# Layer 0 of a cross network contracted with plain float32 products in place of split ones

## What was changed

Layer 0 of groups 1 to 15 is contracted as that of group 0 is: one plain float32 product for each of the seven pieces, straight from `z` and the folded weights, which now lie in a buffer of their own. `zhi`, `zlo` (four buffers each), `w0hi`, `w0lo` and the instructions that fill them are gone. A pair product now waits for the contraction of the piece two before it (`z_used`), where it waited for the split of that piece. The lists of the other steps stay.

```diff
-NZ = 4
-ZHI_AFTER = ([1, 2, 4, 6, 9, 11, 13], [2, 3, 4, 6, 8, 9, 13])
-ZLO_AFTER = ([1, 2, 3, 4, 6, 8, 8], [2, 2, 3, 5, 6, 7, 8])
...
-        w0hi = sb("w0hi", [P, NJ * H], F32R)
-        w0lo = sb("w0lo", [P, NJ * H], F32R)
+        w0_sb = sb("w0_sb", [P, NJ * H])
...
-        zhi = sb("zhi", [P, NZ, GROWS], F32R)
-        zlo = sb("zlo", [P, NZ, GROWS], F32R)
...
-            def zhi_out(g, j):
-                act.wait_ge(z_done, g * NJ + (j + 1))
-                act.wait_ge(z_used, g * NJ + max(j - NZ + 1, 0))
-                n = NPAIR if j < NJ - 1 else LASTP
-                nc.scalar.activation(zhi[0:n, j % NZ, :], z[0:n, j % 2, :], ACT.Copy).then_inc(zhi_done, 1)
...
                 if not isinstance(g, int):
-                    dve.wait_ge(zlo_done, g * NJ + max(j - 1, 0))
+                    dve.wait_ge(z_used, g * NJ + max(j - 1, 0))
                 elif j >= 2:
                     dve.wait_ge(z_used, j - 1)
-                n = NPAIR if j < NJ - 1 else LASTP
+                n = NPAIR if j < NJ - 1 else NREST
                 nc.vector.tensor_tensor(z[0:n, j % 2, :], ring[0:n, b, :], a3[0:n, :], ALU.mult).then_inc(z_done, 1)
-
-            def zlo_out(g, j):
-                dve.wait_ge(zhi_done, g * NJ + (j + 1))
-
-                to, rows = (zlo, slice(0, P)) if j < NJ - 1 else (zhi, slice(COPIES[2], LASTP))
-                nc.vector.tensor_tensor(to[rows, j % NZ, :], z[rows, j % 2, :], zhi[rows, j % NZ, :].bitcast(F32),
-                                        ALU.subtract).then_inc(zlo_done, 1)
...
-            nc.vector.tensor_tensor(w0b_st[0:NPAIR, :], w0a_st[0:NPAIR, :], w0b_st[0:NPAIR, :], ALU.add).then_inc(w0_added, 1)
...
-            nc.vector.tensor_copy(w0hi[:, :], w0b_st).then_inc(w0_folded, 1)
...
-            nc.vector.tensor_tensor(w0lo[:, :], w0b_st, w0hi[:, :].bitcast(F32), ALU.subtract).then_inc(w0_folded, 1)
...
+            nc.vector.tensor_tensor(w0_sb[0:NPAIR, :], w0a_st[0:NPAIR, :], w0b_st[0:NPAIR, :], ALU.add).then_inc(w0_done, 1)
...
             def contract0(g, j):
                 if j == 0:
                     pe.wait_ge(clo_done, g * len(PIECES))
-                pe.wait_ge(zlo_done, g * NJ + (j + 1))
-                m = slice(j * H, (j + 1) * H)
-                if j == NJ - 1:
-                    nc.tensor.matmul(cur0_ps[:, :], w0hi[0:LASTP, m], zhi[0:LASTP, j % NZ, :],
-                                     start=False, stop=True).then_inc(z_used, 1)
-                    return
-                nc.tensor.matmul(cur0_ps[:, :], w0hi[:, m], zhi[:, j % NZ, :], start=(j == 0), stop=False)
-                nc.tensor.matmul(cur0_ps[:, :], w0lo[:, m], zhi[:, j % NZ, :], start=False, stop=False)
-                nc.tensor.matmul(cur0_ps[:, :], w0hi[:, m], zlo[:, j % NZ, :], start=False, stop=False).then_inc(z_used, 1)
+                pe.wait_ge(z_done, g * NJ + (j + 1))
+                n = NPAIR if j < NJ - 1 else NREST
+                nc.tensor.matmul(cur0_ps[:, :], w0_sb[0:n, j * H:(j + 1) * H], z[0:n, j % 2, :],
+                                 start=(j == 0), stop=(j == NJ - 1)).then_inc(z_used, 1)
```

More of the change, by code:

```diff
@@ L224, in build @@
         consts_done = sem("consts_done")
-        w0_added = sem("w0_added")
-        w0_folded = sem("w0_folded")
         w0_done = sem("w0_done")
@@ L241, in build @@
         z_done = sem("z_done")
-        zhi_done = sem("zhi_done")
-        zlo_done = sem("zlo_done")
         z_used = sem("z_used")
@@ L315, in _ @@
                 sp.dma_start(idx[:, :], ids[bass.ts(turn, P), :]).then_inc(idx_in, 16)
-            sp.wait_ge(zlo_done, NG * NJ)
+            sp.wait_ge(z_used, NG * NJ)
             sp.wait_ge(xs_done, NG)
@@ L498, in body @@
                             a3_out(g + 1, bank(("A",), turns))
-                        for j, x in enumerate(ZHI_AFTER[turns]):
-                            if x == at:
-                                zhi_out(g + 1, j)
                         if at == XR_STAGE_AFTER[turns]:
@@ L513, in _ @@
             act.sem_inc(s_done, START)
-            act.sem_inc(zhi_done, NJ)
             act.dma_start(w1_stage.rearrange("p (f m) -> p f m", m=H),
@@ L630, in body @@
                                 pair_product(g + 1, j, bank(("B", j), turns))
-                            if ZLO_AFTER[turns][j] == at:
-                                zlo_out(g + 1, j)
                         for i in range(len(PIECES)):
@@ L638, in body @@
                     halve(t, s)
-            dve.sem_inc(zlo_done, NJ)
             dve.wait_ge(const_in, 16)
@@ L646, in _ @@
             dve.wait_ge(w0_in, 32)
-            nc.vector.tensor_tensor(w0b_st[0:NPAIR, :], w0a_st[0:NPAIR, :], w0b_st[0:NPAIR, :], ALU.add).then_inc(w0_added, 1)
-            dve.wait_ge(w0_added, 1)
-            nc.vector.tensor_copy(w0hi[:, :], w0b_st).then_inc(w0_folded, 1)
-            dve.wait_ge(w0_folded, 1)
-            nc.vector.tensor_tensor(w0lo[:, :], w0b_st, w0hi[:, :].bitcast(F32), ALU.subtract).then_inc(w0_folded, 1)
-            dve.wait_ge(w0_folded, 2)
-            last_copy = (slice(COPIES[1], COPIES[1] + NREST), slice((NJ - 1) * H, NJ * H))
-            nc.vector.tensor_copy(w0hi[last_copy], w0lo[last_copy].bitcast(F32)).then_inc(w0_done, 1)
+            nc.vector.tensor_tensor(w0_sb[0:NPAIR, :], w0a_st[0:NPAIR, :], w0b_st[0:NPAIR, :], ALU.add).then_inc(w0_done, 1)
             dve.wait_ge(w1hi_done, 1)
@@ L737, in contract_first @@
                 n = P if j < NJ - 1 else NREST
-                nc.tensor.matmul(cur0_ps[:, :], w0b_st[0:n, j * H:(j + 1) * H], z[0:n, j % 2, :],
+                nc.tensor.matmul(cur0_ps[:, :], w0_sb[0:n, j * H:(j + 1) * H], z[0:n, j % 2, :],
                                  start=(j == 0), stop=(j == NJ - 1)).then_inc(z_used, 1)
```

## What the kernel has to compute

```python
e = jnp.stack([tbl_0[ids[:, 0]], ..., tbl_38[ids[:, 38]]], axis=1)   # 512 x 39 x 16
x0 = xk = e
for W in [f0, f1, f2]:                       # (39*39, 128), (128*39, 128), (128*39, 128)
    z = jnp.einsum('bfd,bgd->bfgd', x0, xk).reshape(b, f * g, d)
    cur = jnp.einsum('bpd,pm->bmd', z, W)
    outs.append(cur)
    xk = cur
z = jnp.sum(jnp.concatenate(outs, axis=1), axis=-1)      # 512 x 384
h = jnp.concatenate([z, dense_ctx], axis=1)
h = jnp.maximum(h @ W_top1 + b_top1, 0.0)
h = jnp.maximum(h @ W_top2 + b_top2, 0.0)
y = h @ W_top3
```

## The kernel as it stood

| | before |
|---|---|
| median of 3 runs | 759.24 us (758.68 to 767.88) |
| span of the profiled execution | 754.9 us |
| TensorE products (PE) | 672.4 us busy, 89% |
| TensorE weight loads (PEld) | 516.0 us, 68% |
| VectorE (DVE) | 577.4 us, 76% |
| ScalarE (ACT) | 531.8 us, 70% |
| GpSimd (POOL) | 503.1 us, 67% |
| granted TensorE clock | 0.9 or more of full speed in 39 of the 40 slices |

### One profiled run, no edit

One profiled execution on the slowest core, in us unless ns is written; L12 is line 12 of the kernel. 1 busy time (PEld: TensorE's weight loads), 2 busy tenths in 40 slices (PEclk: granted clock), 3 DMA queues, 4 the chain that ended last, 5 costly groups with the idle time before them and its releaser, 6 DMA issues.

```text
span 754.9 us, 12906 instructions
## 1 busy us (share of the span) xinstructions
PE 672.4 (89%) x2843; PEld 516.0 (68%) x2843; DVE 577.4 (76%) x1452; ACT 531.8 (70%) x1799; POOL 503.1 (67%) x482
## 2 busy tenths in 40 slices
PE   0028999988998999998998999889999999999998
PEld 0024887766786878776786877667875788888863
DVE  2203999988897899999897999887970799999810
ACT  0202888886886888887887888867870788889912
POOL 7876488889568688987488888884360255555720
PEclk9999999999999999999999999998999999999999
DMA  9400000000000000000000000000000000002000
GB/s 264 99 7 7 3 3 3 2 4 4 1 3 5 3 3 2 3 2 3 0 3 6 3 3 2 3 2 0 1 1 0 2 0 0 0 0 74 1 1 0
DMA packets 10007, 9.90 MB, mean 13 GB/s; under 512 B 3650, under 2 KB 6658, under 8 KB 9955
## 3 DMA queue, kind: packets, MB, share of 16 engines
q1 hardware_dynamic: 3698, 5.55, 2.7%
q0 software_dynamic: 4992, 1.29, 1.6%
q10 hardware_dynamic: 1264, 2.56, 1.2%
HBM read 9.38 MB, written 0.00 MB: 12 GB/s over the span
## 4 chain that ended last, share of the span: by engine, by line
POOL 42%; PE 36%; issue 18%; DVE 1%; ACT 1%; DMA 1%; POOLq 1%; ACTq 0%; DVEq 0%
POOL e_sb L331 16%; POOL prod L353 8%; POOL prod L350 7%; PE ring L745 7%; PE ring L746 7%; PE ring L747 7%; POOL prod L355 5%; PE cur_ps L760 5%; POOL xbd L343 4%; PE ring L771 2%; POOL cur L357 2%; PE ring L754 2%; PE ring L718 1%; PE ring L865 1%; PE cur_ps L732 1%
## 5 line engine op out<-in xcount | busy, mean ns | idle before, releaser
L407 ACT ACTIVATE prod<-ring,xr 128x128 f32<-128x128 f32 x1472 | 418.4, 393 | 44.9 <-PE ring L747 42.6
L602 DVE SCALAR_TENSOR_TENSOR prod<-ring,xr,prod 128x128 f32<-128x128 f32 x1024 | 283.2, 342 | 58.1 <-ACT prod L407 49.9
L745 PE MATMUL ring<-w1hi,chi 128*128 128x512 f32 (+1 forms) x640 | 261.6, 409 | 2.0 <-DVE prod L602 1.1
L746 PE MATMUL ring<-w1lo,chi 128*128 128x512 f32 (+1 forms) x640 | 250.6, 391 | 0.0
L747 PE MATMUL ring<-w1hi,clo 128*128 128x512 f32 (+1 forms) x640 | 249.8, 390 | 0.0
L331 POOL DMA_INDIRECT e_sb<-tbl,idx x156 | 178.1, 1142 | 49.4 <-issue 39.7
L350 POOL TENSOR_TENSOR prod<-prod 128x512 f32<-128x512 f32 x64 | 91.5, 1430 | 150.9 <-DVE prod L613 150.9
L745 PEld LDWEIGHTS ring<-w1hi,chi 128*128 128x128 f32 x640 | 121.6, 190 | 40.6 <-ACT prod L407 4.1
L746 PEld LDWEIGHTS ring<-w1lo,chi 128*128 128x128 f32 x640 | 121.7, 190 | 26.3
L747 PEld LDWEIGHTS ring<-w1hi,clo 128*128 128x128 f32 x640 | 121.2, 189 | 26.4
L353 POOL TENSOR_TENSOR prod<-prod 128x512 f32<-128x512 f32 x64 | 90.9, 1420 | 8.6 <-POOL prod L350 7.0
(11 more groups left out here) (73 smaller groups left out, 581.4 us busy)
## 6 DMA issues: line engine op xcount, KB each, us to landing
e_sb<-tbl,idx POOLq DMA_INDIRECT x156, 2.6
xt<-w_top SPq DMA_DIRECT2D x1, 768.0 KB, 4.7
prod<-consts SPq DMA_DIRECT2D x1, 600.0 KB, 3.9
z<-w_top SPq DMA_DIRECT2D x1, 512.0 KB, 5.1
prod<-w0a SPq DMA_DIRECT2D x1, 448.0 KB, 7.4
prod<-w0b SPq DMA_DIRECT2D x1, 448.0 KB, 9.0
idx<-ids SPq DMA_DIRECT2D x4, 19.5 KB, 1.6
a<-w_top SPq DMA_DIRECT2D x1, 32.0 KB, 4.6
```

The source lines that it names most:

```text
L407: ins = nc.scalar.activation(prod[:, s % 2, FQ * k + i, :], ring[:, b, i * H:(i + 1) * H], ACT.Copy, scale=xr[:, s, f:f + 1])
L602: ins = nc.vector.scalar_tensor_tensor(out=v, in0=ring[:, b, i * H:(i + 1) * H], scalar=xr[:, s, f:f + 1], in1=v, op0=ALU.mult, op1=ALU.add)
L745: nc.tensor.matmul(o, chi[:, c], w1hi[:, w], start=True, stop=False)
L746: nc.tensor.matmul(o, chi[:, c], w1lo[:, w], start=False, stop=False)
```

## Expected

The prediction took TensorE to set the main loop's pace, closely followed by VectorE. It summed 759.2 + 23 (plain products) - 17 (waits recovered) + 4 (new buffer wait) to about 770 us, range 757 to 785.

## Measured

Run time went up by 0.78%.

The change makes the kernel a little slower: 764.13 us against 758.27 us (medians of 20 runs each), a ratio of 1.0078 with a 95% interval of 1.0061 to 1.0096, or 5.9 us.

The account below looks back on a forecast made before the run.

Parts of the forecast that it names:

- +23 for the plain products: TensorE's layer-0 contraction in 15 groups: seven plain products, 6.0 us, replace nineteen products, 4.5 us, adding 23 us.
- -17 for waits given back: TensorE's waiting in the main loop: some 17 of 23 us come back once the split on ScalarE and VectorE goes.
- +4 for the new buffer wait: Three bodies that also transpose: with two z buffers instead of four, VectorE lags and TensorE with it, 4 us in all.
- The direction: Whole kernel: a little slower, still within 2%; chances 0.58 within 2%, 0.38 slower by more, 0.04 faster by more.
- the three named waits: TensorE's waits: GpSimd's sum 9.4 us, about 6 recovered; split's low part 8.3, all; ScalarE's copy 5.4, about 3.
- The relief of VectorE as the reason: VectorE loses 71.5 us of low-part work, so halving ends sooner and GpSimd delivers its sum to TensorE sooner.
- The other side: Strongest contrary case on TensorE: all 23 us of waiting disappear, new buffer wait costs nothing, about 758 us; no separate chance.

## Looking back

### Why the prediction held, and which terms were mis-sized

The prediction was 770 us, +23 for the plain products, -17 for waits given back, +4 for the new buffer wait. The time came to 764.1 us. The main cause of the outcome is that two large terms nearly cancel, and that a third, the buffer wait, tips the sum: with four buffers in place of two the same change was a little faster than the kernel before, 755.7 us. The direction was forecast rightly, and so was the sign of each term. That the sum came within 6 us is in part luck, since the waits given back were forecast 9 us too small and the buffer wait 4 us too small, and these errors have opposite signs. Going from the kernel before one step at a time:

| step | ratio to before | step |
|---|---|---|
| before (split, three products) | 1 | |
| split removed, four buffers for `z`, three products | 0.9657 | -3.4%, about -26 us |
| then plain products | 0.9972 | +3.2%, about +24 us |
| then two buffers (the change) | 1.0078 | +1.1%, about +8 us |

The steps are differences of ratios, times 758 us; by the intervals of the ratios the first two are known to some 6 us and the third to 2 us. The size of a step depends on the order: with the split kept the plain products cost 10.5 us and not 24, since some 18 of the 29 us that they cost in bodies without a wait are then absorbed, 11 of them in shorter waits.

*The price of the plain product.* The prediction put seven plain products in place of nineteen float32r ones at 1.5 us per group, 23 us in all. Late bodies without a wait grew by 1.95 us, which is 29 us for fifteen groups. With 76 rows in the last piece in place of 12 they grew by some 1.55 us only, so the price per product was right, and what the prediction put at nothing is the short last piece, 0.4 us per group or 6 us in all where nothing absorbs it. (End to end the kernel with 76 rows took 761.2 us, 3 us less than the change, with overlapping intervals.) The end-to-end price, 24 us with the other engines relieved, fits the 23 us by luck: about 5 of the 29 us were again absorbed in bodies in which TensorE still waited.

*The waits given back.* This step was mis-sized: 17 us forecast, 26 us measured. As a list of waits it was about right. From the kernel before to the kernel after the three named waits, for GpSimd's sum, for the split and for ScalarE's copy, fell from 23.1 to 5.3 us, by 17.8 us, though the sum and the copy gave back 7.8 and 1.7 us where 6 and 3 us were expected. But waits were not all that came back. With the split removed, four buffers and the three float32r products kept, TensorE's idle time fell by 17.7 us, and its busy time fell by another 9.9 us though it ran the same 2843 products. The prediction put this second part at nothing. Most of it fits the clock: behind some of its long waits TensorE's granted clock halved. The kernel before, stretches of 3 us around its wait for the split (stretch, length, busy time of each engine, granted clock), and the products right behind that wait:

```profile
504.00:507.00 3.00, 3.00 (x14) 2.15 (x12) 1.45 (x2) 2.37 (x9) 2.91 (x4) 1.00 0.03 3
507.00:510.00 3.00, 0.14 (x2) 0.08 (x1) 2.94 (x3) 0.00 (x0) 2.84 (x3) 0.83 0.01 3
510.00:513.00 3.00, 3.00 (x8) 2.61 (x9) 3.00 (x13) 1.31 (x6) 0.88 (x2) 0.50 0.00 0
513.00:516.00 3.00, 3.00 (x12) 2.24 (x11) 1.99 (x4) 1.59 (x5) 1.37 (x1) 0.53 0.00 0
```

```profile
509.93 0.79 PE L727 MATMUL cur_ps<-zhi,w0hi 76*128 76x512 f32 x1 [2.86 <-DVE zhi L578]
...
510.94 0.63 PE L746 MATMUL ring<-w1lo,chi 128*128 128x512 f32 x1
511.37 0.63 PE L747 MATMUL ring<-w1hi,clo 128*128 128x512 f32 x1
```

After 2.86 us of standing still the clock was 0.50, the lower of its two levels (1.2 and 2.4 GHz), for more than 5 us, and products stood 0.43 us apart in place of 0.23. The same stretches after the change show 1.00:

```profile
507.00:510.00 3.00, 2.46 (x9) 1.72 (x10) 3.00 (x7) 1.46 (x7) 1.31 (x1) 1.00 0.00 0
510.00:513.00 3.00, 3.00 (x11) 1.62 (x10) 2.97 (x4) 1.27 (x6) 2.84 (x3) 1.00 0.00 0
```

Over its profiled execution the kernel before had a mean granted clock of 0.989, the kernel after 0.996 and the one without the split, with three products and four buffers, 0.998. In 19 runs of the kernel before on one chip, the four with a mean clock of 0.982 to 0.984 took 760.4 to 762.5 us and the four with 0.993 took 754.4 to 757.5 us, some 0.6 us for each 0.001. So the step from 0.989 to 0.998 is worth 5 to 7 us as an estimate, the larger figure being 0.9% of 755 us. That is most of the 9.9 us; the rest was not taken apart. The prediction did not look at the clock row, where one slice of 40 showed it. The Trainium skill, page "TensorE: Matmul & The Clock Gate", section "What's actually happening", names the two rates 1.2 and 2.4 GHz. The trace agrees with two levels, 0.50 and 1.00; the distance of products grew from 0.23 to 0.43 us, by 1.9 times.

*The relief of VectorE as the reason.* The prediction gave VectorE's lost subtractions as what frees GpSimd's sum. That is part of it. With VectorE's subtractions alone put back, the kernel with plain products and four buffers took 761.4 us against 755.7 us without them. But with the whole split kept and only the plain products put in, GpSimd's wait fell as well, from 9.4 to 1.2 us: here a slower TensorE waited less for the others, with their load unchanged. The prediction did not separate these two.

*The new buffer wait.* The prediction placed it in the three bodies with transpositions, where the last pair product, at the end of the second tile, waits for the fifth contraction in the third. The trace shows it there. Its size was too small: 4 us forecast, 8 us measured by giving `z` four buffers. In the traces these three bodies got shorter by 1.7 to 2.0 us each, 5.5 us together, and the bodies without transpositions by 2.4 us together, up to 0.8 us in one, which the prediction left out. TensorE's waits for GpSimd's sum, 1.6 us in all after the change, are no longer listed with four buffers, as VectorE's halving, and GpSimd behind it, come sooner. The waits that name the buffer sum to 2.5 us and undersell it.

*The other side.* The prediction gave 758 us for the case in which the 23 us of the named waits go and the buffer wait costs nothing; by its own terms the sum is 759 us. With four buffers the new contraction took 755.7 us, with 4.3 us of waiting for ScalarE's copy left. So this way was real, and two buffers barred it.

### What to carry to other kernels

When work moves from a busy engine's helpers to the busy engine itself, price both in the stretches where that engine never waits: there a body grew by the full 1.95 us, while with the split kept and waits in the earlier bodies more than half of the 29 us was absorbed. Count the buffers that vanish along with the removed step: the split had decoupled VectorE from TensorE by four buffers, and dropping to two cost 8 us, more than the net loss of 5.9 us. And read the granted clock beside each long wait, since the wait's own length is only part of its price.

### What the runs showed of the hardware that was not expected

TensorE's clock fell to half after single waits of 2.5 to 2.9 us, but not after every one: in the kernel before, waits of 2.49, 2.71 and 2.86 us were followed by stretches with a clock of 0.50 to 0.58, two others of 2.49 and 2.66 us by none. Nor is a wait of that length needed. In the kernel after, the clock fell behind a wait of 1.87 us that ended at 245.27 us, and in the kernel before it fell once with TensorE busy without a gap since 714 us. The two stretches, first after and then before:

```profile
246.00:249.00 3.00, 3.00 (x11) 2.33 (x10) 2.33 (x6) 3.00 (x12) 2.54 (x5) 0.65 0.01 5
```

```profile
723.00:726.00 3.00, 3.00 (x6) 1.08 (x5) 0.00 (x0) 0.75 (x2) 0.45 (x1) 0.67 0.00 0
```

So the halved clock of the kernel before is not due to its waits alone.

A plain product of 12 rows between products of 128 rows cost 0.38 us more than one of 76 rows. With 12 rows the weights of the product behind it were loaded 1.05 us after its start, with 76 rows 0.43 us after. The Trainium skill, page "TensorEngine Tiling (Array Packing)", section "Key Properties", says that a change of tiling mode drains TensorE. Whether products of 12 rows run in another mode than those of 128, so that the gap is such a drain, no run here shows.
